# Short convolution as products with diagonal matrices, log series on GpSimd, attention scores of four batches at once, and a new order of stages

### Which function is being tuned?

```python
x = x + _L0_xattn_ref(_layernorm(x), ctx_2048, ...)      # decayed mean of a context of 257 tokens, layer norm
x = x + _L0_attn_ref(_layernorm(x), ...)                 # softmax over channels (256 x 256) of each batch
x = x + _L0_ffn_ref(_layernorm(x), ...)                  # ternary weights
x = x + _L1_xattn_ref(_layernorm(x), ctx_2048, ...)      # 16 heads, latent keys, rope, 9 keys kept
x = x + _L1_attn_ref(_layernorm(x), ...)                 # gated delta rule, below
x = x + _L1_ffn_ref(_layernorm(x), ...)                  # 2 of 8 experts, written as 8 weighted ones

def _L0_attn_ref(x, Wq, Wk, Wv, Wo):
    scores = einsum('bes,bfs->bef', qT, kT) / sqrt(8)
    attn = softmax(scores, -1)
    ...

def _L1_attn_ref(...):
    def conv(x, w):                                      # 4 taps along the 32 tokens, per channel
        xp = pad(x, ((0, 0), (3, 0), (0, 0)))
        y = sum(xp[:, i:i + T, :] * w[:, i] for i in range(4))
        return silu(y)
    q, k, v = conv(x @ Wq.T, conv_q), conv(x @ Wk.T, conv_k), conv(x @ Wv.T, conv_v)
    q, k = l2norm(q), l2norm(k)
    beta = sigmoid(x @ Wb.T)
    g = -exp(A_log) * softplus(x @ Wa.T + dt_bias)       # softplus needs a log: here a series
    ... # S = S*exp(g); S += k (beta*(v - k S)); o = q S, over the 32 tokens, 6 heads
    o = rmsnorm(o) * o_norm_w * silu(x @ Wg.T)
    return o @ Wo.T

def _L1_ffn_ref(x, Wg, W1, W2, W3):
    w = softmax over the two largest of x @ Wg.T, zero elsewhere
    return sum(w[e] * ((silu(x @ W1[e]) * (x @ W2[e])) @ W3[e]) for e in range(8))
```

### What does the change do?

Five things are done together. The three older taps on VectorE go, and the newest on ScalarE; instead ScalarE copies the projections to SBUF with three zero columns ahead of each batch, and TensorE multiplies by a diagonal matrix per chunk and tap (5 x 4 a tile), adding the four taps in PSUM; the diagonals are loaded from HBM as 1.3 MB. The log series moves from VectorE to GpSimd, as does the product of the gate and the norm's weight. The scores of the first attention of all four batches are made at once, in the tile's four banks. For three of the norms VectorE only subtracts the mean, and 1/deviation is applied where the products that follow are evicted. Two products with a single row of operands are made with 128 rows, of which 127 are zero. The order of the stages is new throughout.

```diff
+            my.CX = view(free, 960, QKVC, BT, S + CK - 1)
+            my.PS = PSX[:, 4 * t:4 * t + 4]
+            my.Y = [my.PC[:, 1, 0:3 * P], my.PD[:, 2 * P:3 * P], my.PD[:, 3 * P:4 * P]]
...
+            sp.wait_ge(s["prep_pool"], 2)
+            sp.dma_start(row1[0:1, :], w["rows"][:, 1:NROWS]).then_inc(s["ld_rows"], 16)
...
+            sp.wait_ge(*at(TILES - 1, "f_ps", 2))
+            sp.dma_start(taps.rearrange("p c k n -> p (c k n)"), w["conv"]).then_inc(s["ld_conv"], 16)
...
+            pool.memset(row1, 0.0)
+            pool.memset(biasrep, 0.0)
...
 # gpsimd, lane_e
+                pool.memset(my.CX.rearrange("p c b n -> p (c b) n")[:, :, 0:CK - 1], 0.0).then_inc(sem(t, "pads"), 1)
+                yield "e.log"
+                ...
+                series(pool.tensor_tensor(z, y, y, MUL))
+                series(pool.tensor_scalar(acc, z, 2.0 / (2 * LOG_TERMS - 1), 2.0 / (2 * LOG_TERMS - 3), MUL, ADD))
+                for n in range(LOG_TERMS - 3, -1, -1):
+                    series(pool.tensor_tensor(acc, acc, z, MUL))
+                    series(pool.tensor_scalar(acc, acc, 2.0 / (2 * n + 1), None, ADD))
+                series(pool.tensor_tensor(acc, acc, y, MUL))
+                series(pool.tensor_tensor(cs[:, 36:42], acc, cs[:, 54:60], ADD))
+                pool.tensor_tensor(cs[:, 36:42], cs[:, 36:42], nega[:], MUL).then_inc(sem(t, "decay_log"), 1)
...
+                pool.tensor_tensor(my.GS, my.GS, onw.unsqueeze(1).to_broadcast([P, SH, SD]), MUL).then_inc(sem(t, "gated"), 1)
...
 # tensor
-                last = mm(PSX[:, 4 + k, 0:HALF], ones4[0:1, :], row1[:, k * HALF:(k + 1) * HALF], start=True, stop=True)
+                last = mm(PSX[:, 4 + k, 0:HALF], ones_pp[:], row1[:, k * HALF:(k + 1) * HALF], start=True, stop=True)
...
-                mm(my.PA[:, 0, 0:D], ones4[0:1, :], biasrep[0:1, :], start=True, stop=False)
+                mm(my.PA[:, 0, 0:D], ones_pp[:], biasrep, start=True, stop=False)
...
-                def scores0(first):
+                def scores0():
                     for e in range(DC):
-                        for b in range(first, first + 2):
+                        for b in range(BT):
                             rows = slice(b * S, (b + 1) * S)
-                            last = mm(my.PA[:, b % 2, e * D:(e + 1) * D], my.QK0[rows, e * P:(e + 1) * P],
+                            last = mm(my.PS[:, b, e * D:(e + 1) * D], my.QK0[rows, e * P:(e + 1) * P],
...
+                def conv(part, chunks):
+                    for n, c in enumerate(chunks):
+                        for k in range(CK):
+                            last = mm(my.Y[part][:, n * P:(n + 1) * P].rearrange("p (b s) -> p b s", b=BT), taps[:, c, k],
+                                      my.CX[:, c, :, k:k + S], start=k == 0, stop=k == CK - 1)
+                    last.then_inc(sem(t, "y_ps"), 1)
...
 # scalar
-                    for c in range(3 * part, min(3 * part + 3, QKVC)):
-                        last = act.activation(my.CY[:, c], my.conv_bank[part][:, c % 3 * P:(c % 3 + 1) * P], ACT.Copy,
-                                              scale=convw[:, c, CK - 1:CK])
+                    act.copy(my.CX[:, c].rearrange("p c b n -> p (c b) n")[:, :, CK - 1:],
+                             my.conv_bank[part][:, 0:n * P].rearrange("p (a s) -> p a s", s=S)).then_inc(sem(t, "cv"), 1)
...
-                    act.activation(my.CTH[:, cs], my.CY[:, cs], ACT.Tanh, scale=0.5).then_inc(sem(t, "cv_tanh"), 1)
+                    act.activation(my.CTH[:, cs].rearrange("p c n -> p (c n)"), my.Y[part], ACT.Tanh,
+                                   scale=0.5).then_inc(sem(t, "cv_tanh"), 1)
...
 # vector
+            def norm_centre(t, lane, k, src):
+                my = tiles[t]
+                dve.wait_ge(*at(t, f"ln_stats_{lane}", 3 * k + 1))
+                dve.tensor_scalar(my.XN[:], src, my.mv[lane][:, 0:1], None, SUB).then_inc(sem(t, f"ln_x_{lane}"), 1)
...
-                norm_scale(t, "a", 1, my.X[:])
+                norm_centre(t, "a", 1, my.X[:])
...
-                norm_scale(t, "b", 0, my.X[:])
+                norm_centre(t, "b", 0, my.X[:])
...
-                def tap(k, chunks, signal, before):
-                    ...
-                        last = dve.scalar_tensor_tensor(y, src[:, :, 0:S - back_by], convw[:, c, k:k + 1], y, MUL, ADD)
...
-                def log_term():
-                    ...
-                    dve.scalar_tensor_tensor(acc, acc, 1.0 / (2 * n + 1), z, ADD, MUL).then_inc(sem(t, "log"), 1)
...
+                norm_centre(t, "c", 0, my.X[:])
                 yield "c.scale1"
-                norm_scale(t, "c", 0, my.X[:])
+                dve.wait_ge(*at(t, "ln_rstd_c"))
+                dve.tensor_scalar(my.ve["c"][:, 0:1], my.ve["c"][:, 1:2], 0.5, None, MUL).then_inc(sem(t, "half_rstd"), 1)
...
+                dve.tensor_scalar(cs[:, 48:56], cs[:, 56:64], my.ve["c"][:, 1:2], my.ve["c"][:, 1:2], MUL, MUL).then_inc(sem(t, "route"), 1)
...
 # host, the layout of the weights
+    def on_diagonals(v):
+        d = np.zeros((P, QKVC, CK, P), np.float32)
+        p = np.arange(P)
+        d[p, :, :, p] = v.reshape(QKVC, P, CK).transpose(1, 0, 2)
+        return d.reshape(P, QKVC * CK * P)
```

More of the change, by code:

```diff
@@ L66 @@
[L66 to L70, removed]
@@ L76 @@
[L76 to L80, removed]
@@ L81 @@
[L81 to L85, removed]
@@ new lines @@
+a.s0_0/1 a.s0_1/1 p.sums/0 a.av0/0 a.at0_0/1 a.s0_2/1 a.at0_1/1 a.s0_3/1 a.av0_T/0 p.nega/0 a.krope2/0 a.krope3/0
+a.krope/0 p.scales/0 b.mask/1 a.av0_out/0 a.at0_2/1 p.ternary0/0 a.at0_3/1 a.krope2/1 a.krope3/1 a.krope/1 a.klrope/0
+a.scale3/0 p.ternary1/0 p.ternary2/0 p.value0/0 a.av0/1 a.klrope/1 p.value1/0 a.av0_T/1 a.normf/0 b.keysT0/1
+b.keysT1/1 p.query/0 a.up0/0 a.up0_1/0 a.up1/0 a.up1_1/0 a.av0_out/1 a.up2/0 a.up2_1/0 a.down0/0 a.scale3/1 b.mask/0
+a.down1/0 b.keysT0/0 a.down2/0 a.normf/1 b.keysT1/0 b.stats/0 b.kleftT/0 b.kl/0 a.up0/1 b.scale0/0 a.up0_1/1
@@ new lines @@
+b.normq/0 a.up1/1 b.qc/0 a.up1_1/1 a.up2/1 b.shift/0 b.q0/0 b.q1/0 b.q2/0 a.up2_1/1 b.q3/0 a.down0/1 b.qT0/0
+b.rope0/0 b.rope1/0 b.rope2/0 a.down1/1 a.down2/1 b.stats/1 b.kl/1 b.qT1/0 b.qT2/0 b.rope3/0 b.qT3/0 b.maskb/0
+b.scale0/1 b.rope0/1 b.kleftT/1 b.s0/0 b.normq/1 b.s1/0 b.n0/0 b.qc/1 b.shift/1 b.p0/0 b.p0_1/0 b.s2/0 b.n1/0 b.q0/1
+b.q1/1 b.p1/0 b.p1_1/0 b.s3/0 b.n2/0 b.q2/1 b.q3/1 b.qT0/1 b.rope1/1 b.rope2/1 b.p2/0 b.p2_1/0 b.o0/0 b.s4/0 b.qT1/1
+b.qT2/1 b.qT3/1 b.n3/0 b.p3/0 b.maskb/1 b.p3_1/0 b.s5/0 b.s0/1 b.n4/0 b.s1/1 b.n0/1 b.p4/0 b.p4_1/0 b.o1/0 b.s6/0
@@ new lines @@
+b.n5/0 b.p0/1 b.p0_1/1 b.s2/1 b.n1/1 b.p5/0 b.p5_1/0 b.s7/0 b.p1/1 b.n6/0 b.p1_1/1 b.s3/1 b.n2/1 b.p6/0 b.p6_1/0
+b.o2/0 b.n7/0 b.p2/1 b.p2_1/1 b.o0/1 b.p7/0 b.p7_1/0 b.s4/1 b.n3/1 b.o3/0 b.p3/1 b.p3_1/1 b.s5/1 b.rope3/1 b.n4/1
+b.up0/0 b.up1/0 e.stats/0 b.p4/1 b.p4_1/1 b.o1/1 e.scale/0 b.s6/1 e.norm5/0 b.n5/1 b.p5/1 b.p5_1/1 b.s7/1 b.n6/1
+e.gba/0 e.softplus/0 e.qkv0/0 e.log/0 b.p6/1 b.p6_1/1 b.o2/1 b.n7/1 e.qkv1/0 e.conv0/0 b.p7/1 b.p7_1/1 e.conv1/0
+b.o3/1 e.silu0/0 e.silu1/0 e.decays/0 e.dts/0 b.up0/1 b.up1/1 e.stats/1 e.scale/1 e.conv2/0 c.gram0/0 c.gram1/0
@@ new lines @@
+e.silu2/0 c.ss/0 e.norm5/1 c.values/0 c.mask/0 e.gba/1 c.unit/0 c.r1/0 c.bv/0 e.softplus/1 e.qkv0/1 c.r2/0 e.qkv1/1
+e.log/1 c.r3/0 c.r3_1/0 e.conv0/1 c.r4/0 c.r4_1/0 e.conv1/1 e.silu0/1 e.silu1/1 e.decays/1 c.r5/0 c.r5_1/0 e.dts/1
+e.conv2/1 c.r6/0 c.r6_1/0 c.gram0/1 e.silu2/1 c.gram1/1 c.ss/1 c.values/1 c.mask/1 c.unit/1 c.r7/0 c.onorm/0 c.r1/1
+c.bv/1 c.r2/1 c.onorm_scale/0 c.r3/1 c.oT/0 c.r3_1/1 c.r4/1 c.r4_1/1 c.out/0 c.r5/1 c.r5_1/1 c.scale1/0 c.norm6/0
+c.r6/1 c.r6_1/1 c.route/0 c.r7/1 c.onorm/1 c.route_probs/0 c.m0/0 c.onorm_scale/1 c.m1/0 c.oT/1 c.m2/0 c.out/1 c.m3/0
@@ L88 @@
+c.m4/0 c.scale1/1 c.norm6/1 c.m5/0 c.route/1 c.route_probs/1 c.m0/1 c.m6/0 c.m7/0 c.m1/1 c.m2/1 c.gT0/0 c.m3/1 c.m4/1
+c.gT1/0 c.gT2/0 c.m5/1 c.down0/0 c.m6/1 c.m7/1 c.down1/0 c.gT0/1 c.gT1/1 c.down2/0 c.gT2/1 c.down0/1 c.down1/1
+c.down2/1
 """.split()
@@ L223 @@
     "e_dve": """
-        ln_stats_e ln_stats_e ln_stats_e ln_x_e gates gates gates log conv log conv log conv log conv log
-        conv log conv log conv log conv log conv log vconv3 log vconv3 log vconv3 gates cv_u cv_u dexn
-        vconv4 gates vconv4 gates gates vconv4 gates cv_u
+        ln_stats_e ln_stats_e ln_stats_e ln_x_e gates gates log gates log gates log gates gates cv_u cv_u
+        dexn cv_u
     """.split(),
@@ L266, in perceiver_kernel @@
         Wqkv, Wgba = WS[:, :, 0:QKVC * P], WS[:, :, QKVC * P:]
-        convw = sb("convw", [P, QKVC, CK])
+        taps = W13[:].rearrange("p k c n -> p (k c n)")[:, 0:QKVC * CK * P].rearrange("p (c k n) -> p c k n", c=QKVC, k=CK)
         nega = sb("nega", [P, SH])
@@ L599, in lane_e, with series @@
                 rstd(t, "e", 0)
+                pool.memset(my.CX.rearrange("p c b n -> p (c b) n")[:, :, 0:CK - 1], 0.0).then_inc(sem(t, "pads"), 1)
+                yield "e.log"
```

(94 more changed lines are left out.)

168 lines of the change are left out of this document (63 added, 105 removed).

### What does the profiler show before the change?

One profiled execution on the slowest core, in us unless ns is written; L12 is line 12 of the kernel. 1 busy time (PEld: TensorE's weight loads), 2 busy tenths in 40 slices (PEclk: granted clock), 3 DMA queues, 4 the chain that ended last, 5 costly groups with the idle time before them and its releaser, 6 DMA issues.

```text
span 212.2 us, 4732 instructions; the slowest of 8 cores (208.8 to 212.2 us)
## 1 busy us (share of the span) xinstructions
PE 190.4 (90%) x1846; PEld 150.9 (71%) x1846; DVE 137.8 (65%) x517; ACT 94.4 (44%) x268; POOL 40.4 (19%) x80
## 2 busy tenths in 40 slices
PE   7789889978999999999899988879786889999994
PEld 7657667645897679657575766648665569999983
DVE  3375774399944564978898676795987555775310
ACT  2020247894735546466887635422441241224220
POOL 1001716800551160104000010052035002100000
PEclk9985999999999999999999999996955696999999
DMA  4999999990299200000000000000000000000000
GB/s 75 269 324 314 301 268 308 266 234 17 67 305 370 78 3 0 2 0 0 3 0 2 0 2 3 0 3 0 3 8 0 3 6 0 0 3 0 0 25 25
DMA packets 11847, 17.43 MB, mean 82 GB/s; under 512 B 2257, under 2 KB 9297, under 8 KB 11826
## 3 DMA queue, kind: packets, MB, share of 16 engines
q1 hardware_dynamic: 11826, 17.14, 27.4%
HBM read 16.88 MB, written 0.26 MB: 81 GB/s over the span
## 4 chain that ended last, share of the span: by engine, by line
PE 70%; DVE 16%; ACT 5%; DMA 4%; issue 2%; SPq 1%; POOL 1%; DVEq 0%
PE psx L640 25%; PE psx L899 6%; PE psx L1112 4%; DMA LT<-in_rows 4%; PE psx L915 4%; PE psx L905 4%; PE psx L953 3%; PE psx L883 3%; PE psx L1024 3%; PE psx L839 2%; DVE stat_a L1516 2%; DVE W L1428 2%; DVE LT L1657 2%; PE psx L689 1%; PE psx L893 1%
## 5 line engine op out<-in xcount | busy, mean ns | idle before, releaser
L640 PE MATMUL psx<-WM,XNT 128*128 128x176 f32 x128 | 22.6, 333 | 0.0
L640 PEld LDWEIGHTS psx<-WM,XNT 128*128 128x128 f32 x128 | 20.9, 203 | 0.5 <-DVE LT L1910 0.3
L1263 ACT ACTIVATE CT<-CT,stat_b 128x257 f32<-128x257 f32 x32 | 16.1, 502 | 10.3 <-DVE stat_b L1595 10.0
L899 PE MATMUL psx<-LT 128*128 128x257 f32 x64 | 17.1, 387 | 0.9 <-ACT LT L1256 0.9
L1595 DVE CUSTOM_DVE_ANT_0 CT<-CT,psx 128x257 f32<-128x257 f32 x32 | 13.0, 420 | 3.8 <-PE psx L899 3.3
L640 PEld LDWEIGHTS psx<-XNT,W 128*128 128x128 f32 x112 | 13.2, 192 | 1.0 <-issue 1.0
L640 PE MATMUL psx<-XNT,W 128*128 128x128 f32 x112 | 13.5, 275 | 0.0
L899 PEld LDWEIGHTS psx<-LT 128*128 128x128 f32 x64 | 10.8, 190 | 3.2 <-ACT LT L1256 1.3
L1365 ACT ACTIVATE LT<-psx 128x176 f32<-128x176 f32 x16 | 5.1, 317 | 17.1 <-PE psx L640 17.1
L1607 DVE TENSOR_SCALAR CT<-CT,stat_b 128x256 f32<-128x256 f32 x32 | 11.3, 354 | 1.1
L1279 ACT COPY LT<-psx 128x512 f32<-128x512 f32 x16 | 9.3, 581 | 5.5 <-PE psx L905 5.4
(11 more groups left out here) (275 smaller groups left out, 426.3 us busy)
## 6 DMA issues: line engine op xcount, KB each, us to landing
CT<-in_ctxT SPq DMA_DIRECT2D x4, 514.0 KB, 11.1
WM<-in_W_o SPq DMA_DIRECT2D x1, 2048.0 KB, 18.7
up<-in_W_up SPq DMA_DIRECT2D x1, 1792.0 KB, 13.9
WM<-in_W1T SPq DMA_DIRECT2D x1, 1408.0 KB, 8.3
WM<-in_W2T SPq DMA_DIRECT2D x1, 1408.0 KB, 13.0
WM<-in_W3T SPq DMA_DIRECT2D x1, 1408.0 KB, 16.4
W<-in_W_attn SPq DMA_DIRECT2D x1, 1024.0 KB, 11.8
WS<-in_W_delta SPq DMA_DIRECT2D x1, 844.0 KB, 9.5
```

The costliest lines, as they stand in the source:

```text
L640: last = mm(o, lhs(c), rhs(c), start=c == 0, stop=c == n - 1)
L899: mm(my.PB[:, q, 0:T], my.QT[:, b, (2 * pb + q) * P:(2 * pb + q + 1) * P], my.KT[:, b], start=True, stop=True).then_inc(sem(t, "s_ps"), 1)
L1263: act.activation(my.EX[k % 2][:, q], my.EX[k % 2][:, q], ACT.Exp, bias=my.stat["b"][:, m:m + 1], scale=-1.0, accum_out=my.stat["b"][:, m + ...
```

### How fast was the old version?

| | |
|---|---|
| median of 3 runs | 216.35 us (215.44 to 233.08) |
| the profiled execution | 214.37 us, span of its slowest core 212.2 us |
| PE (TensorE) busy | 190.4 us, 90% |
| DVE (VectorE) busy | 137.8 us, 65% |
| ACT (ScalarE) busy | 94.4 us, 44% |
| POOL (GpSimd) busy | 40.4 us, 19% |
| chain that ended last, by engine | PE 70%, DVE 16%, ACT 5%, DMA 4% |
| mean granted TensorE clock, 8 cores | 0.935 to 0.951 |

### Did it help?

New time over old: 0.9693, so faster.

The kernel with the whole change takes 211.34 us (209.34 to 214.28) beside 216.41 us before: a ratio of 0.9693, with a 95% interval of 0.9605 to 0.9781. Timed again on another chip it took 209.92 us beside 215.96 us, 0.9703 (0.9634 to 0.9772). It is faster by 3%.

What follows compares the result with a forecast made beforehand. With TensorE busy in 190 of 212 us, its idle and lower-clock stretches were what counts. Gains of 2 + 1 + 1 + 1.5 = 5.5 us led from 216.35 to about 211 us; predicted 211.2 us, 80% between 206 and 217.5.

Steps and rivals of the forecast that it cites:

- four terms: Gains summed: 2 us VectorE work traded for TensorE products, 1 us deviation, 1 us scores, 1.5 us clock.
- The clock term: Full-row products and fuller TensorE work at 150 to 160 us may keep the clock up: up to 7 us, counted 1.5.
- The trade of VectorE against TensorE: Delta stage: 4 to 5 us off VectorE, less 2.5 to 3 us of added diagonal products; 2 us counted.
- the log chain: Delta stage: seventeen dependent GpSimd operations, 4.1 to 4.8 us against some 5 on shared VectorE; decay at best 1 us earlier.
- the price of the products: 40 diagonal products take about 5.0 us, perhaps half in TensorE's idle time; 2.5 to 3 us counted.
- The deviation applied at evictions: 0.56 to 0.61 us on GpSimd leaves the path before three transposes, mostly covered by other work; 1 us counted.
- the scores of four batches at once: First attention: making the scores of four batches at once saves about 1 us of waits.
- The tail: After the delta stage TensorE works through 35 us of expert products, which pass a gain on to the end unchanged.

### Why was the prediction right in sum and wrong in its terms?

The forecast was 211.2 us, a gain of 5.5 us in four terms. The kernel takes 211.34 us, and 209.92 us in the second timing, 3.0% less than before. The measured steps from the kernel before to the kernel after are these: full-row products alone 0.9943; with all the rest but the convolution on TensorE 0.9885; with it 0.9703.

**The main cause.** The gain arises in the delta stage. Averaged over the cores, both kernels reach the end of tile 1's latent attention together (137.2 us before, 137.5 us after), and from there to the end of its delta rule the kernel before needs 42.1 us and the kernel after 38.5 us. The largest part shown there is the convolution as diagonal products on TensorE, worth 3.9 us: with the taps put back on VectorE the kernel took 0.9885 of before in place of 0.9703. The full-row products are a condition of it: with only the two products put back to one row of operands, the kernel took 216.73 us beside 215.25 us before, 1.0075, so all of the gain was gone, and tile 1 reached the end of its latent attention at 141.5 us, 4.0 us late. In the old kernel they alone gave 1.3 us (0.9943).

**The clock term was mis-sized.** The prediction counted 1.5 us for the full-row products and for fuller TensorE work in the delta stage together. The first of them is worth 1.3 us in the old order and 8.0 us in the new one (0.037 of 216 us; 6.8 us between the medians). In the old order with one-row products four of eight cores stood at half clock for 3.4 to 6.9 us between 13 and 22 us. In the new order seven of eight did, for 3.4 to 10.2 us, and seven also for 6.8 us later, beginning between 26 and 32 us. That later fall is not made by the one-row product of tile 1, which comes 1.3 to 2.6 us behind its start: with full rows 13 of 16 cores have it too, but for 3.4 us. TensorE waits 1.82 us for ScalarE just ahead of it in both kernels. So the full rows remove the first fall and go with a shorter second one, 2.6 to 3.0 us at half clock up to 45 us in place of 11.5. An estimate from these figures, half of the difference, is 4.3 us, and 4.0 us is what the cores were late. TensorE is the engine that the start hangs on there: tile 1 left the first norm at 34 to 38 us in place of 31 to 35. What makes the rest of the 8.0 us is in part the slowest core, which loses more than the mean (6.3 beside 4.9 us in the profiled executions), and in part open. The step that failed was to read the clock from the profile of the old order only; what the new order would do to the idle time between 20 and 35 us was not asked. The fuller TensorE work in the delta stage did raise the clock, as forecast: from 19.2 us at half clock between 120 and 180 us to 9.0 to 9.4 us.

**The trade of VectorE against TensorE was right in kind and too pessimistic.** The prediction took 4 to 5 us from VectorE, less 2.5 to 3 us of added products, for 2 us. It measured 3.9 us. With the taps on VectorE and as many unread products on TensorE the kernel took 0.9922. Against the kernel after, 0.9703, that is 0.022, 4.7 us for the taps alone, near the 4 to 5 us forecast for the taps and the log chain together. Against the kernel with the taps and no products, 0.9885, it is 0.8 us for 40 products, where 2.5 to 3 us were counted; the two intervals allow up to 2.0 us. The failed step is the price of the products, and it failed twice. Their TensorE time was halved: a product in f32 leaves two records, so the forty cost 10.2 us of busy time and not 5.0. And what that costs at the end was put too high all the same. In part they fell into TensorE's idle time (it waited 3.09 us for tile 1's decay table in the kernel with the taps on VectorE and without the products). And the clock from 128 to 172 us rose from 0.73 to 0.77 up to 0.83 to 0.88, which paid for most of the rest. The Trainium skill, TensorE: Matmul & The Clock Gate, Part 1: The HAM clock gate, puts it as "activity releases the throttle", and here the trace agrees.

**A higher clock without the lighter VectorE brought nothing.** The unread products gave the clock back and the time stayed. What they left as it was is VectorE's way to the silu of tile 1, 17.3 to 17.5 us from the residual with the taps on 14 of 16 cores, with or without the products; with the diagonal products it is 13.7 to 15.2 us, and in the kernel before 15.6 to 17.0 us. There TensorE at 1.00 does not help, since VectorE hands it the next operands. Behind the silu it does: to the end of tile 1's delta rule it is 25.7 to 27.2 us with the taps and no products, 23.6 to 24.6 us with the unread ones and 23.9 to 25.1 us with the diagonal ones. That is the gain that pays for the products. The higher clock by itself, without added work, was not measured.

**The log chain was priced right in sum.** It was forecast at 4.1 to 4.8 us on GpSimd for seventeen dependent operations, and took 4.35 us on tile 1 for fifteen, 0.20 to 0.25 us each and 0.29 us with the handover. The decay table started 14.1 us after the residual in place of 15.4 us (core 7), 1.3 us earlier, where 1 us had been forecast. Core 7 is the mildest case: on the cores whose clock did not fall around 140 us the table started 12.6 us after the residual, and over the cores of the kernel before it was 15.4 to 16.8 us. How much of that is the log chain's own was not measured.

**The other terms.** The deviation applied at evictions and the scores of four batches at once were to bring 1 us each. One norm can be read directly: on core 0, from the residual of tile 0's delta rule to the transpose, the kernel before takes 2.43 us (166.80 to 169.23) and the kernel after 1.60 us (166.17 to 167.77), so 0.8 us are off that path. How much of it reaches the end was not measured by itself. All that is neither convolution nor full rows (norms, scores, the log on GpSimd, the new order) together is worth 0.9943 - 0.9885 = 0.006, 1.3 us, less than the 2 us counted for two of its parts; the intervals of the two ratios overlap. The order by itself stays unpriced: the new parts forced into the old order took 232.84 us, because tile 1's first scores then stood behind the ternary weights on VectorE, and that says only that parts and order belong together.

**The tail passed the gain on, as forecast.** From the delta rule of tile 1 to the last residual it is 28.2 us before and 28.1 us after on core 0, where 35 us had been named.

The three measured steps, 1.3 us for the full rows alone, 1.3 us for norms, scores, log and order with them, and 3.9 us for the convolution, add up to 6.5 us beside the 6.0 and 5.1 us between the medians. The forecast of 5.5 us came near because the convolution brought about twice what was counted and the norms and scores less: luck, as the misses cancel. The full rows' 1.3 us is what they bring in the old order; the steps would have other sizes in another sequence.

### What carries over to other kernels?

In these kernels a product with one row of operands took as much TensorE time as a full one and did not keep the clock as a full one did; where it stands next to idle time and the clock matters, zeros in the unused rows can buy the clock back for a memset. Work moved from a critical VectorE to TensorE was nearly free (0.8 us for 10.2 us of products) in a stretch where TensorE waited and its clock was low, even with TensorE 90% busy over the whole: ask what the stretch's own waits are. When two explanations (less VectorE work, a higher clock) forecast the same time, add unread work that restores the clock and leaves VectorE as it was. And a clock that falls near a suspect instruction is dated before the instruction is blamed: the second fall began before it.

### What did the runs show of the hardware?

Two products of 278 columns took 1.20 us together with one row of operands and 1.21 us with 128 at full clock, and both count as busy. Yet with one-row products 5 of 16 cores kept a granted clock of 1.00 from 15 to 25 us, with full rows 46 of 48. The Trainium skill, TensorE: Matmul & The Clock Gate, Part 1: The HAM clock gate, says that the clock is set by how busy TensorE has been recently. In these runs busy time as the profile counts it did not decide this fall, and the rows of the operands did, beside idle time. In the new order a second fall, beginning between 26.1 and 29.1 us, came with full rows as well, on 13 of 16 cores.

Added TensorE work was nearly free in the delta stage. With 40 more products, 10 us of TensorE time, the eight cores reached the end of tile 1's delta rule at 180.5 us on average in place of 179.4 us, and the timed difference was 0.8 us, while the granted clock between 128 and 172 us was 0.83 to 0.88 in place of 0.73 to 0.77.
